# First two output units taken together, with the last head's first ticks spread over both, and two key rotations one tile later

**Profiler page.** One profiled execution on the slowest core, in us unless ns is written; L12 is line 12 of the kernel. 1 busy time (PEld: TensorE's weight loads), 2 busy tenths in 40 slices (PEclk: granted clock), 3 DMA queues, 4 the chain that ended last, 5 costly groups with the idle time before them and its releaser, 6 DMA issues.

```text
span 2951.7 us, 45499 instructions; the slowest of 8 cores (2946.2 to 2951.7 us)
## 1 busy us (share of the span) xinstructions
PE 2842.5 (96%) x13556; PEld 1299.7 (44%) x13556; DVE 1534.7 (52%) x2513; ACT 1190.7 (40%) x1670; POOL 361.9 (12%) x466
## 2 busy tenths in 40 slices
PE   3799999999999999999999999999999999999996
PEld 2444444444444444444444444344444444444442
DVE  5823873773675575476476377255524114213314
ACT  4711761762762663574475375255510001001000
POOL 2210001011111111101100000011111111111110
PEclk7999999999999999999999999999999999999997
DMA  9733356455655636545642222353359658656754
GB/s 270 244 40 43 44 62 72 65 65 65 72 62 55 85 42 69 63 65 65 69 68 40 36 37 44 122 193 140 136 177 301 214 184 263 245 191 212 242 191 147
DMA packets 112626, 354.36 MB, mean 120 GB/s; under 512 B 12808, under 2 KB 12808, under 8 KB 91400
## 3 DMA queue, kind: packets, MB, share of 16 engines
q1 hardware_dynamic: 66024, 266.45, 26.4%
q0 software_dynamic: 46368, 85.00, 25.7%
HBM read 388.14 MB, written 81.79 MB: 159 GB/s over the span
## 4 chain that ended last, share of the span: by engine, by line
PE 92%; DMA 3%; DVE 2%; issue 1%; ACT 1%; SPq 0%; DVEq 0%; POOLq 0%; ACTq 0%
PE bank L498 44%; PE bank L527 29%; PE bank L363 8%; PE bank L347 8%; DMA xs<-x 2%; PE bank L371 1%; PE bank L433 1%; DMA out<-h 1%; PE bank L334 1%; DVE bst L719 1%; DMA wo<-wos 0%; DVE h L930 0%; PE bank L423 0%; ACT xsn L574 0%; PE bank L391 0%
## 5 line engine op out<-in xcount | busy, mean ns | idle before, releaser
L498 PE MATMUL bank<-xnT,wb 128*128 128x512 bf16 x6144 | 1505.6, 380 | 15.3 <-ACT xnT L580 15.3
L608 ACT ACTIVATE e<-bank,small 128x512 bf16<-128x512 f32 x1088 | 841.5, 776 | 548.1 <-PE bank L347 483.7
L498 PEld LDWEIGHTS bank<-xnT,wb 128*128 128x128 bf16 x6144 | 598.9, 98 | 713.3 <-issue 23.0
L527 PE MATMUL bank<-aoT,wo 128*128 128x512 bf16 x3584 | 841.5, 380 | 0.8 <-DMA wo<-wos 0.8
L811 DVE TENSOR_TENSOR esum<-esum,e 128x512 fp32r<-128x512 f32 x840 | 582.1, 693 | 224.5 <-ACT e L608 188.3
L527 PEld LDWEIGHTS bank<-aoT,wo 128*128 128x128 bf16 x3584 | 348.8, 98 | 419.0 <-issue 9.5
L363 PE MATMUL bank<-e,vt 128*128 128x512 bf16 x1088 | 414.7, 381 | 6.6 <-DVE q L819 3.2
L347 PE MATMUL bank<-q,kt 128*128 128x512 bf16 x1088 | 413.4, 380 | 3.0 <-DVE q L770 2.3
L635 ACT ACTIVATE sq<-d 128x512 f32<-128x512 bf16 x124 | 77.8, 627 | 649.7 <-DVE d L858 649.7
L1104 POOL DMA_DIRECT2D wb<-wqkv x192 | 102.6, 534 | 1578.6 <-PE bank L498 1543.7
L832 DVE TENSOR_TENSOR h<-bank,h 128x512 f32<-128x512 f32 x128 | 88.0, 688 | 399.7 <-PE bank L527 398.9
(11 more groups left out here) (84 smaller groups left out, 1075.3 us busy)
## 6 DMA issues: line engine op xcount, KB each, us to landing
wo<-wos SPq DMA_DIRECT2D x128, 1024.0 KB, 5.0
wb<-wqkv POOLq DMA_DIRECT2D x192, 256.0 KB, 10.3
xs<-x SPq DMA_DIRECT2D x32, 1024.0 KB, 18.0
wos<-wo POOLq DMA_DIRECT2D x128, 256.0 KB, 14.8
h<-xt SPq DMA_DIRECT2D x128, 256.0 KB, 5.2
out<-h SPq DMA_DIRECT2D x128, 256.0 KB, 9.1
aod<-q SPq DMA_DIRECT2D x28, 512.0 KB, 3.1
aoT<-aod SPq DMA_DIRECT2D x4, 3584.0 KB, 17.2
```

Of the source, the lines that this page charges most:

```text
L498: m = nc.tensor.matmul(heads4(pbank[n % 2]), wblk[blk_slot(b)][:, (ci % 8) * 128:(ci % 8 + 1) * 128], xchunk(g, ci), start=(ci == 0), stop ...
L527: m = nc.tensor.matmul(pbank[u % 2], wob[u % NW][:, ci * 128:(ci + 1) * 128], src, start=(ci == 0), stop=(ci == NCH - 1))
L608: nc.scalar.activation(ering[step % 4][:, :], sbank[step % 2], AF.Exp, bias=cvals[:, 3:4], scale=cvals[:, 2:3]).then_inc(s_ex, 1)
```

**Timings so far.**

| what | value |
|---|---|
| median of 3 runs | 2950.61 us (2949.99 to 2950.61) |
| profiled execution | 2953.22 us, span of the slowest core 2951.7 us |
| spans of the 8 cores | 2946.2 to 2951.7 us |
| busy: TensorE / VectorE / ScalarE / GpSimd | 96% / 52% / 40% / 12% |
| chain that ended last, by engine | PE 92%, DMA 3%, DVE 2%, issue 1%, ACT 1% |
| one exponential on ScalarE, 128x512 (L608) | 776 ns |
| load of a 1024 KB output weight block, to landing | 5.0 us |
| load of 3584 KB of head outputs (`aoT`), to landing | 17.2 us |

**Task.**

```python
q = rope((x @ Wq).reshape(b, s, 32, 128));  k = rope((x @ Wk).reshape(b, s, 8, 128));  v = x @ Wv
scores = jnp.einsum('bkgqm..', ...) / np.sqrt(128)          # causal, 4 query heads per key head
out = softmax(scores) @ v  -> @ Wo
...
x = x + attention(_layernorm(x))
gates = softmax over the top 2 of (flat @ Wr.T), others -inf   # 4 experts
mid = jnp.einsum('tf,erf->ter', flat, A);  delta = sum_e gates * (mid @ B_e) * SCALE
x = x + lowrank(_layernorm(x))
```

**Patch.** The first two output units become one stretch: chunks 0 to 27 of both, then the wait for the last head's first four outputs, then chunks 28 to 31 of both. The 16 ticks that lay in the first unit lie evenly over the 56 matmuls; the second unit has no ticks of its own, and the ticks of each later unit move one unit on (5 in the third unit, and so on). The matmul of the first shift and two of the small matmuls move from the second unit into the third. ScalarE takes the last value evacuation after 4 of the 16 ticks, where it was 8. In the normalisation, VectorE rotates the key units 0 and 1 after the statistics of tiles 7 and 11, where it was 6 and 10.

```diff
@@ unit_ticks
     u = n - NU
-    first = 0 if u == 0 else min(NTICK, 16 + 5 * (u - 1))
-    return 7, first, min(NTICK, 16 + 5 * u)
+    if u < 2:
+        return 7, 16 * u, 16
+    return 7, min(NTICK, 16 + 5 * (u - 2)), min(NTICK, 16 + 5 * (u - 1))
@@ tensor_program
-        for u in range(NPU):
+        def out_product(u, ci):
+            src = (aoT[u // 32 % 2][:, ci * 512:(ci + 1) * 512] if ci < 28
+                   else qhead(7, u // 32, ci - 28))
+            m = nc.tensor.matmul(pbank[u % 2], wob[u % NW][:, ci * 128:(ci + 1) * 128], src,
+                                 start=(ci == 0), stop=(ci == NCH - 1))
+            if ci == NCH - 1:
+                m.then_inc(s_wo, 1)
+
+        ka, at_mm = tick_slots(NU, 55)
+        for u in range(2):
+            bank_free(NU + u)
+            if u == 0:
+                e.wait_ge(s_aol[0], 16)
+            e.wait_ge(s_wol[u], 16)
+            for ci in range(28):
+                out_product(u, ci)
+                for s in at_mm.get(28 * u + ci, ()):
+                    tick(ka, s)
+                if u == 0 and ci == 15:
+                    v_transposes(NU - 1)
+        e.wait_ge(s_ao, 7 * NT + 4)
+        for u in range(2):
+            for ci in range(28, NCH):
+                out_product(u, ci)
+
+        for u in range(2, NPU):
             g, j = divmod(u, 32)
-            ka, at_mm = tick_slots(NU + u, 27 if u == 0 else 32)
+            ka, at_mm = tick_slots(NU + u, 32)
...
-            if u >= 2:
-                e.wait_ge(s_h, u - 1)
-            else:
-                bank_free(NU + u)
+            e.wait_ge(s_h, u - 1)
...
-                if ci == 8 and j == 2:
+                if ci == 2 and u == 2:
+                    shift_product(0)
+                if ci == (16 if u == 2 else 8) and j == 2:
                     mid_product(u - 2)
...
                 if ci == 16 and j == 1:
                     shift_product(g)
-                if ci == 24 and u and j != 1:
+                if ci == 24 and j != 1:
                     mid_product(u - 1)
@@ scalar_program
-            early = (a + b) // 2 if u == 0 else min(b, a + 2)
+            early = (a + b) // 4 if u == 0 else min(b, a + 2)
@@ vector_program
-            if n in (6, 10, 15):
-                rope(UNIT_NO[(0, "K", 0, (n - 6) // 4)])
+            if n in (7, 11, 15):
+                rope(UNIT_NO[(0, "K", 0, (n - 7) // 4)])
```

More of the change, by code:

```diff
@@ L525, in tensor_program @@
                     e.wait_ge(s_ao, 7 * NT + 4 * (g + 1))
[L526 to L530, removed]
+                out_product(u, ci)
                 for s in at_mm.get(ci, ()):
                     tick(ka, s)
-                if u == 0 and ci == 15:
-                    v_transposes(NU - 1)
                 if ci == 13 and len(dl) == 4:
```

**Estimate beforehand.** TensorE was taken to bound the kernel almost everywhere (96% busy), so only its gaps could be won. From 2950.6 us, 5 us for the output units and 2 us for the normalisation gave 2943.6 us, range 2939.5 to 2948.5.

**Outcome.** The kernel needs nearly the same time, 0.2% less.

The changed kernel takes 2944.98 us against 2950.61 us; the ratio is 0.998, with a 95% interval of 0.9972 to 0.9988. The forecast was 2943.6 us, within 2939.5 to 2948.5. Some executions of both kernels ran with one die at a lower clock; without them the medians are 2944.72 and 2950.58 us, and the ratio here and the times and ratios of the experiments leave them out too. The ratio lies on the border between the forecast's "faster by over 0.2%" and "within 0.2%".

What follows compares the result with a forecast made beforehand.

Steps and rivals of the forecast that it cites:

- faster by over 0.2%: Outcome class for the whole kernel's time against the kernel before; given a chance of 0.58.
- within 0.2%: Outcome class for the whole kernel's time against the kernel before; given a chance of 0.37, with slower at 0.05.
- TensorE in the first output unit waits for ScalarE's exponentials and the chain behind them, about 10 us of 26.2: First output unit: own work about 16 us; the missing 10 us are exponential and scaled-output waits and stretched matmuls.
- Spreading gives TensorE 7 us more of its own work under the same ticks, and ScalarE nearly keeps up: First two output units: the same ticks over both give TensorE 7 us more own work, so ScalarE nearly keeps up.
- The 2.60 us wait, one slow spell and half a microsecond stay, so the gain is 5 us: Joined output units: fifth tile's wait for third tile's output, spell after it and units' end remain, about 5 us; gain 5.
- Moving the rotations gains 2 us: Normalisation: rotating one tile later, when both key units are done, removes VectorE's 2.62 and 3.07 us waits; gain 2 us.
- the second runs on to the last tile: Normalisation: the saving from the second moved key rotation (3.07 us wait) reaches the last tile, whose load waits for TensorE.
- The first rotation's saving is partly lost to loads: Normalisation: part of the saving from the first moved key rotation (2.62 us wait) goes to tile loads VectorE then meets.
- The strongest way to the other side: Two weight blocks and the reload asked for at once, a later unit waits some 4 us, tiles stay load-bound: 2952 us.

**Why the prediction was right, and which of its terms was not.**

The main cause of the 5.6 us gained (2950.61 to 2944.98) is that the last head's first 16 ticks (a tick: one score matmul, one exponential, one matmul with the values) are spread over 56 output matmuls in place of 28. With the output units changed and the rotations left as they were, the kernel took 0.9979 of the time before; with the two units taken together but the ticks still bunched in the first 28 matmuls it took 0.9996. From the first output matmul to the column sums of the 32nd unit the eight cores need 302.1 us before, 301.2 us with the units joined and the ticks bunched, and 297.2 us with the ticks spread.

Point by point:

- **TensorE in the first output unit waits for ScalarE's exponentials and the chain behind them, about 10 us of 26.2: right in size.** 4.9 us are gained, another 4.3 us went when the third tile of the last head got a bank of its own (297.2 to 292.9 us), and a wait of 1.17 us is left there: 10.4 us together. But the longest wait that the profile before puts down to an exponential, 2.08 us at 1905.95 us, was for something else. Three more lines of that timeline show it:

```profile
1901.94 0.38 PE L347 MATMUL bank<-q,kt 128*128 128x512 bf16 x1
...
1903.81 0.43 DVE L796 TENSOR_TENSOR e<-e,tri_sb 128x512 bf16<-128x512 bf16 x1 [2.28 <-ACT e L608]
...
1905.02 0.68 DVE L819 TENSOR_TENSOR q<-bank,rcp 128x512 bf16<-128x512 f32 x1
```

  The ticks go tile by tile, four, three, two and one for the first four tiles, so the matmul that waits, the eighth with values, is the first of the third tile. By the program it needs the eighth exponential, which the tenth score, at 1901.94, had to wait for as well and so was long done, and the accumulator bank that VectorE frees with the first tile's scaled output, at 1905.02 to 1905.70. In the changed kernel the same matmul waits 1.30 us, and six of the eight cores put that down to the scaled output. ScalarE still sets the pace, but by way of VectorE, which had just waited 2.28 us for an exponential before it came to the output.
- **Spreading gives TensorE 7 us more of its own work under the same ticks, and ScalarE nearly keeps up: right.** The wait of a score for an exponential (0.51 us) is gone, the one for the first tile's output fell from 2.08 to 1.30 us, and the spell at half clock behind it, which all eight cores had before, is gone on all. Bunching the ticks again brought the two waits back as 0.50 and 2.08 us.
- **The 2.60 us wait, one slow spell and half a microsecond stay, so the gain is 5 us: right in size (4.9), partly by luck.** The wait is 2.64 us after the change. It is a chain through one accumulator bank: the fifth tile's values need the bank that VectorE frees only after the third tile's sums, logarithm and exponential. The second wait of the same kind, 1.30 us, had not been counted as staying. The slow spell, on the other hand, follows on five of the eight cores only, whose stretch is 297.5 us against 296.7 on the other three, so it costs 0.9 us; the two errors offset each other in part. At the units' end 0.19 us is left, and 0.65 us more on those three cores. The Trainium skill's page "Trainium Kernel Development and Optimization", section Best Practices, says that consistent bubbles can mean that SBUF or PSUM ran out. The trace agrees for the two PSUM banks in which the last head's outputs took turns: with a third one both waits went, and the kernel took 2940.71 us, ratio 0.9966.
- **Moving the rotations gains 2 us: wrong, nothing is seen.** With the rotations alone moved, the kernel took 0.9997 of the time before (0.9987 to 1.0008), which by itself would leave room for 2 us; but with the output units changed, the stretch from the end of tile 9's statistics to the last key unit takes 56.2 us with the rotations in their old place and 56.2 us with them moved. The step that failed is the one from VectorE's waits to the end: "the second runs on to the last tile". VectorE's waits of 2.62 and 3.07 us are indeed gone, and tile 11's statistics end 4.9 us earlier (106.6 us against 111.5 with the output units changed and the rotations in their old place, the kernel that the next figures compare with too). But the rotation, 2.65 us of work, now stands ahead of tile 12. ScalarE waits 2.95 us for tile 12's statistics, normalises tile 12 first and copies tile 11 behind that, and TensorE's third key unit waits 7.16 us for that copy; before the move it waited 5.79 and 2.18 us a little earlier. Tile 15's statistics end at 139.9 us against 139.5, so nothing reached the end. When the second rotation was put behind tile 12's statistics, that wait fell to 4.1 us and the stretch to the last key unit from 56.2 to 52.9 us.
- **The first rotation's saving is partly lost to loads: it is lost whole.** Tile 7's statistics end at 75.2 us against 78.7, tile 9's at 93.6 against 93.5. On the slowest core VectorE then waits 1.11 and 0.51 us for halves of tile 9, and TensorE 4.71 us for the last block of the first value weights, which is asked for only when tile 7 has landed.
- **The strongest way to the other side, 4 us of waiting for weight blocks after the joined units: it did not come.** The output matmuls wait 0.2 us in all, and not for a load; before it was 0.8 us, for a block.

The forecast of 2943.6 us thus missed the measured 2944.98 us by 1.4 us, and the term of 2 us for the rotations, which was not there, is more than that. The 0.7 us by which the kernel gained more than its output stretch is put down to no stage; the times of the changed kernel that enter the ratio lie 2.2 us apart (2943.95 to 2946.16).

**What to carry to other kernels.**

Where a dependent chain sets the pace for a few microseconds, put more of the busy engine's independent work between its links; joining two blocks without spreading the chain over both gained 0.9 of 4.9 us here, within the spread of the cores. A wait taken off one engine is only a gain if the next thing in that engine's order is not what the others wait for next: follow the moved piece of work one step further before booking it. Where an instruction waits for several things, the engine that a profile names need not be the one that held it: see in the program which of them had been there long before. And to compare a stage, measure it between two events inside it on all cores, since its absolute start differed by 2.6 us between two executions whose code for it was the same.

**What the runs showed of the hardware.**

The same short wait is followed by half clock on some cores and not on others. At the first tick of the first head TensorE waits 2.3 us for a rotation; here are two cores of the changed kernel, core 0 and core 1.

```profile
276.25 0.38 PE L348 MATMUL bank<-q,kt 128*128 128x512 bf16 x1 [2.34 <-DVE q L789]
276.46 1.02 PE L499 MATMUL bank<-xnT,wb 128*128 128x512 bf16 x4
```

```profile
278.89 0.59 PE L348 MATMUL bank<-q,kt 128*128 128x512 bf16 x1 [2.33 <-DVE q L789]
279.27 1.91 PE L499 MATMUL bank<-xnT,wb 128*128 128x512 bf16 x4
280.98 0.63 PE L348 MATMUL bank<-q,kt 128*128 128x512 bf16 x1
```

On core 1 the matmuls run at half clock, and the stretch from the last key unit to the first output matmul takes 1740.9 us instead of 1739.2: the spell costs 1.7 us. Over the seven kernels profiled here it came on 22 of 56 cores, 1 of 8 before the change and 4 of 8 after, so it took back 0.6 us on the mean of the changed kernel's cores. What decides on which cores it comes is open. In such a spell 512-column matmuls start 0.42 us apart (1914.31 to 1914.73 in the joined units), and 0.216 us at full clock (32 in 6.91 us); the Trainium skill's page "TensorE: Matmul & The Clock Gate", section "Wait — 56ns, not 53.3ns?", gives 426.7 and 215.7 ns for the two levels, and the trace agrees.
